# One add per item: moving gathered-row adds, block selection and gate products in an attention loop

## The chip, the cores and the metric

The kernel runs on one core of one Trainium2 chip. The metric is the device time of one execution in microseconds (us). The engines named are TensorE (PE), VectorE (DVE), ScalarE (ACT), GpSimd (POOL) and SyncE, whose queue (SPq) issues most transfers.

## The reference

Layer norm, then two branches on the same normed tokens, both added to the input. The attention branch picks key blocks per query from compressed keys, and attends to them plus a window; the feed-forward branch sends each token to 6 of 32 experts and adds a shared expert.

```python
xn = _layernorm(x)                      # x: 16 x 512 x 256, fp32
x = x + attn(xn) + ffn(xn)
# attn: 16 heads of 16; per query the 8 best of 16 blocks of 32 keys,
# or the last 128 keys; exact softmax over them; W_o
scores = where((in_top8_block | local_window) & causal, q @ k.T * SCALE, -inf)
out = softmax(scores) @ v @ W_o.T
# ffn: 6 experts per token out of 32, weighted, and a shared expert
routed[t] = sum_k weight[t, k] * expert_out[t, k]     # k = 0..5
shared = (silu(xf @ Wg.T) * (xf @ Wu.T)) @ Wd.T
```

## The kernel before, in words

The program has four parts in order: a front (norm, routing, rotated keys), attention on batches 0 to 7 (half 0), the experts, attention on batches 8 to 15 (half 1). Half 0 also scatters token rows to the experts on GpSimd; half 1 also gathers the expert rows back on GpSimd, and VectorE adds them.

Each half works on 16 units: one batch and 8 of its 16 heads. A stage (`stage(u)`, u from -1 to 15) overlaps three units: the row maxima of unit u+1, the exponentials of unit u, and the preparation of unit u+2 (rotated queries, block scores, block selection). A stage has 20 items (NI). Per item TensorE writes one bank of scores for the maxima (`score_max`) and one for the exponentials (`score_exp`); VectorE reduces the first (`maxima`), ScalarE reads the second. There are two banks of each, so `score_max` of item i starts only when `maxima` of item i-2 is done. All else (values, output projection, the shared expert's gate products, transposes) is written in between, at fixed item numbers, in each engine's own program. Each engine runs its program strictly in that written order, and semaphores tie them together. Even stages (first head group of a batch) also carry values, the output projection of the batch before and the gate products; odd stages also carry the transposes of a later batch's tokens.

Block selection of unit u+2 on VectorE: `top_blocks` (MAX8), `mark_blocks` (MATCH_REPLACE8), `block_bias` (thresholds; `sbias` is its first result, then `spart`). TensorE transposes `sbias` (`selection`), ScalarE copies it to `selT`, SyncE's queue stores it to memory and loads it back into the stacked queries of the next stage.

Gathered rows: for each tile of 128 tokens GpSimd issues six indirect gathers (`gather`, L1067) into one of three buffers; VectorE adds the six weighted rows (L1615). The order alternates four tiles that an earlier half left in memory (`total`, in even stages) and four of the running batch (`part`, in odd stages). Before it gathers tile n, GpSimd waits until tile n-3 is summed; where tile n-2 is a `total` tile it first stores that one, which needs it summed, and loads the next `total`. All four adds of a stage stand at items 4, 12, 13, 18 (`ADDS`), six instructions each.

The transposes and products of TensorE other than scores go through two banks (`psA`) in a fixed order; a product can start when the one two places before has been read.

Of the kernel before, what the change touches and what calls it, by code (L numbers as in the profile page):

```python
# [12 lines left out]
ALU = mybir.AluOpType  # L13
# [7 lines left out]
TB = S // P  # L21
# [697 lines left out]
ADDS = (4, 12, 13, 18)  # L719
# [16 lines left out]
def attention(nc, x, xn_d, xs_d, part_d, y_d, out, ks_all, A, K, half):  # L736
# [5 lines left out]
    with ctx:  # L742
# [349 lines left out]
        def _(pe):  # L1092
# [161 lines left out]
            def stage(u):  # L1254
# [3 lines left out]
                for i in range(NI):  # L1258
# [55 lines left out]
        def _(act):  # L1314
# [74 lines left out]
            def stage(u):  # L1389
# [3 lines left out]
                for i in range(NI):  # L1393
# [8 lines left out]
                    if i == 13:  # L1402
                        if prep:
                            selection(u + 2)
                        if exps:
                            copy_out(u, 0)
                    if i == 14 and even:
                        gate(b, 0)
                    if i == 15 and c == 1 and b + 2 < BH:
                        tokens_in(b + 2)  # L1410
                    if i == 17 and prep:
                        diagonals(u + 2, 0)
                    if i == 18 and even:
                        gate(b, 1)
# [17 lines left out]
        def _(dve):  # L1432
# [89 lines left out]
            def mark_blocks(u, name, tiles):  # L1522
# [3 lines left out]
                for i in range(n):  # L1526
# [3 lines left out]
                ins.then_inc(free, 1)  # L1530
                settle(b)
                read(f"{name}{c}", b)

            def block_bias(u):
# [4 lines left out]
                                        force[:, :, None, :].broadcast_to((P, 3, HU, NB)), ALU.max).then_inc(s_sb, 1)  # L1539
                step(b, nc.vector.tensor_tensor(bias[:].rearrange("p (t h) j -> p t h j", h=HU), bias[:].rearrange("p (t h) j -> p t h j", h=HU),  # L1540
# [6 lines left out]
            def selection_part(u, part):  # L1547
                if part == 0:
                    top_blocks(u, "sa", (0, 1))
                if part == 1:  # L1550
                    mark_blocks(u, "sa", (0, 1))
                if part == 2:
                    top_blocks(u, "sb", (2,))
                    mark_blocks(u, "sb", (2,))
                if part == 3:
                    block_bias(u)

# [42 lines left out]
            done = [0]  # L1600

            def add_rows(b):
                n = done[0]
                done[0] += 1
                t, own = summed[n]
                r, u, o = n % RG, n // RG, old[n]
                if own:
                    target = part[:, t % TB, :]
                    dve.wait_ge(s_xr, 16 * b + 16)
                else:  # L1610
                    target = total[:, o % 2, :]
                    dve.wait_ge(s_tl[o % 2], 16 * (o // 2) + 16)
                dve.wait_ge(s_gt[r], 16 * TOPK * (u + 1))
                for k in range(TOPK):
                    ins = nc.vector.scalar_tensor_tensor(target, yk[:, r, k, :], K.weights[:, t, k:k + 1], target, ALU.mult, ALU.add)  # L1615
                    if k < TOPK - 1:
                        ins.then_inc(s_as, 1)
                        dve.wait_ge(s_as, (TOPK - 1) * n + k + 1)
                    else:
                        ins.then_inc(s_ad, 1)  # L1620
# [8 lines left out]
            def stage(u):  # L1629
# [3 lines left out]
                for i in range(NI):  # L1633
# [10 lines left out]
                    if 8 <= i < 12 and prep:  # L1644
# [3 lines left out]
                    if i in (15, 16) and even:  # L1648
                        shared(b, 0, i - 15)
                    if i == 17 and exps:  # L1650
                        rows_out(u, 0)
                    if i == 19 and even:
                        for piece in range(2):
                            shared(b, 1, piece)
# [121 lines left out]
```

## Time and profile before

| | us |
|---|---|
| median of 3 runs (lowest, highest) | 2887.14 (2885.72, 2894.32) |
| the profiled execution, its own time | 2893.51 |
| its span | 2891.9 |
| PE busy | 2319.0 (80%) |
| DVE busy | 1754.5 (61%) |
| ACT busy | 973.2 (34%) |
| POOL busy | 1126.5 (39%) |

The page's slices show the parts: the front to about 450 us, half 0 to about 1235, the experts to about 1950, half 1 to the end. Average shares say little here: what matters is, stage by stage, which wait of TensorE ends last. The chain that ended last covers the last 115 us, where it runs along GpSimd's gathers, and then along the output of the last batch.

### The profile page before, as it was taken

Reading aid. Unit: us, or ns where it says so; the run is one execution under the profiler, and the core shown is the slowest. Engines: PE = TensorE matmul, PEld = TensorE weight load, DVE = VectorE, ACT = ScalarE, POOL = GpSimd, SP = SyncE. Lnnn points to the kernel's source line nnn. Section 1 sums busy time; section 2 is a strip of 40 time slices with the busy share of each in tenths; the row PEclk is TensorE's granted clock in tenths of the full one; section 3 lists DMA queues with packets and bytes.
Section 4 is the critical chain, followed back from the end, with each engine's and each line's share of the span. In section 5 each row is a group of like instructions: output and inputs, shape, how many; then the busy total and the mean of one; then the engine's idle time right before and its main releaser. Section 6 shows DMA issues by size and latency. Waiting matters only on the chain. (4 is left out here: it accounts for less than half of the span.)

```text
span 2891.9 us, 50878 instructions
## 1 busy us (share of the span) xinstructions
PE 2319.0 (80%) x15937; PEld 1771.1 (61%) x15938; DVE 1754.5 (61%) x5929; ACT 973.2 (34%) x2190; POOL 1126.5 (39%) x1384
## 2 busy tenths in 40 slices
PE   2676636888888888929999999994888887887886
PEld 1455424566656655629999999983555565565564
DVE  5656568756665666404553333337777777777764
ACT  1111102444444444412333333321443343343443
POOL 0000016766666650004443333331436446445444
PEclk9667756999999999969999999995998999998998
DMA  5112146666666664155555555546666666656652
GB/s 149 66 66 88 66 138 176 177 180 182 178 172 178 170 154 80 37 230 161 169 170 171 168 170 170 170 151 137 145 133 136 141 137 139 142 127 138 131 129 77
DMA packets 283103, 411.96 MB, mean 142 GB/s; under 512 B 42234, under 2 KB 201859, under 8 KB 282028
## 3 DMA queue, kind: packets, MB, share of 16 engines
q1 hardware_dynamic: 182094, 223.00, 31.3%
q0 software_dynamic: 43824, 119.60, 15.1%
q10 hardware_dynamic: 57010, 67.19, 6.6%
q8 instruction: 90, 1.47, 0.2%
q14 instruction: 85, 0.70, 0.1%
HBM read 238.39 MB, written 172.43 MB: 142 GB/s over the span
## 5 line engine op out<-in xcount | busy, mean ns | idle before, releaser
L1172 PE MATMUL psS_h<-kst_h,qst_h 128*128 128x512 f32 (+3 forms) x1024 | 437.4, 447 | 86.1 <-DVE m_h L1578 52.0
L648 POOL COPY wtile<-w_gate_up 128x512 f32 x416 | 256.9, 647 | 605.8 <-PE psG L616 384.5
L1578 DVE TENSOR_REDUCE m_h<-psS_h 128x1 f32<-128x512 f32 (+2 forms) x768 | 365.2, 504 | 194.3 <-PE psS_h L1177 182.1
L1031 POOL DMA_INDIRECT xs_d<-xns_h,idx_h x384 | 385.5, 1004 | 205.4 <-issue 112.4
L1067 POOL DMA_INDIRECT yk_h<-y_d,gidx_h x384 | 378.8, 987 | 119.1 <-issue 108.9
L616 PE MATMUL psG<-xT,wtile 128*128 128x128 f32 x3328 | 407.4, 276 | 0.0
L1191 PE MATMUL psS_h<-qst_h,kst_h 128*128 128x512 f32 (+3 forms) x1024 | 397.7, 411 | 3.0 <-ACT p0T_h L1383 1.4
L1383 ACT ACTIVATE p1T_h<-psS_h 128x512 f32<-128x512 f32 x384 | 230.7, 603 | 498.4 <-PE psS_h L1196 496.2
L616 PEld LDWEIGHTS psG<-xT,wtile 128*128 128x128 f32 x3328 | 389.7, 193 | 0.5 <-DVE xT L684 0.4
L1172 PEld LDWEIGHTS psS_h<-kst_h,qst_h 128*128 128x128 f32 x1024 | 217.0, 212 | 127.4 <-DVE m_h L1578 62.4
L690 DVE TENSOR_TENSOR hT<-gate,psG 128x256 f32<-128x256 f32 x208 | 87.7, 421 | 298.1 <-ACT gate L660 298.1
L1383 ACT ACTIVATE p0T_h<-psS_h 128x512 f32<-128x512 f32 x256 | 151.7, 596 | 319.0 <-PE psS_h L1196 316.9
L1356 ACT ACTIVATE diag_h<-const_b_h,spart_h 128x128 bf16<-128x128 bf16 x768 | 236.2, 390 | 0.0
L1177 PE MATMUL psS_h<-const_b_h 128*128 128x128 bf16 x1024 | 233.2, 236 | 0.0
L1196 PE MATMUL psS_h<-const_b_h 128*128 128x128 bf16 x1024 | 225.5, 230 | 0.0
L684 DVE COPY xT<-psX 128x512 f32<-128x512 f32 x208 | 143.4, 689 | 118.0 <-PE psX L605 117.9
L626 PE MATMUL psY<-w_down,hT 128*128 x832 | 214.1, 380 | 0.1
L1191 PEld LDWEIGHTS psS_h<-qst_h,kst_h 128*128 128x128 f32 x1024 | 210.3, 205 | 5.9 <-ACT p1T_h L1383 2.4
L660 ACT ACTIVATE gate<-psG 128x256 f32<-128x256 f32 x208 | 79.9, 384 | 348.4 <-PE psG L616 348.4
L1175 PE MATMUL psS_h<-const_b_h,diag_h 128*128 128x128 bf16 x768 | 186.6, 243 | 0.0
L1194 PE MATMUL psS_h<-diag_h,const_b_h 128*128 128x128 bf16 x768 | 182.9, 238 | 0.0
L1572 DVE TENSOR_REDUCE m_h<-psS_h 128x2 f32<-128x512 f32 x128 | 87.8, 686 | 143.7 <-PE psS_h L1177 143.5
(178 smaller groups left out, 4035.3 us busy)
## 6 DMA issues: line engine op xcount, KB each, us to landing
xrow<-xs_d SPq DMA_DIRECT2D x208, 256.0 KB, 2.7
y_d<-yrow ACTq DMA_DIRECT2D x208, 256.0 KB, 2.1
kst_h<-k_split SPq DMA_DIRECT2D x256, 128.0 KB
qst_h<-q_split SPq DMA_DIRECT2D x256, 128.0 KB
k_split<-ksp SPq DMA_DIRECT2D x64, 256.0 KB
q_split<-split_h SPq DMA_DIRECT2D x64, 256.0 KB, 2.3
xin<-in_x SPq DMA_DIRECT2D x16, 512.0 KB, 6.2
xn_d<-xnorm SPq DMA_DIRECT2D x16, 512.0 KB, 4.6
```

What stands on the lines that cost most here:

```text
L616: ins = nc.tensor.matmul(psG[:, d, m, P * i:P * i + P], wtile[:, (j - 1) % R, i, k, I * m:I * m + I], xT[:, d, i, k, :], start=(k == 0), s ...
L626: ins = nc.tensor.matmul(psY[:, d, D * i:D * i + D], hT[:, d, P * i:P * i + P], w_down[:, bass.ds(e, D)], start=True, stop=True)
L648: nc.gpsimd.tensor_copy(wtile[:, j, i], w_all[:, :, bass.ds(cols["v"][2 * j + i], 2 * I)]).then_inc(s_wt[i], 1)
L1031: nc.gpsimd.indirect_dma_start(xs_d, bass.IndirectOffsetOnAxis(ap=idx[:, c, t, k:k + 1], axis=0), xns[:, c, t, :], None).then_inc(s_sc[c], 16)
L1067: nc.gpsimd.indirect_dma_start(yk[:, r, k, :], None, y_d, bass.IndirectOffsetOnAxis(ap=gidx[:, r, k:k + 1], axis=0)).then_inc(s_gt[r], 16)
L1172: nc.tensor.matmul(psS[:, j, at:at + n], qst[c][:, h, P * t:P * t + P], kst[c][:, h, 0:n], start=True, stop=False)
L1177: ins = nc.tensor.matmul(psS[:, j, at + n - P:at + n], ident_b, caus_qk, start=False, stop=True)
L1191: nc.tensor.matmul(psS[:, j, at:at + n], kst[c][:, h, P * t:P * t + P], qst[c][:, h, P * t:S], start=True, stop=False)
L1196: ins = nc.tensor.matmul(psS[:, j, at:at + P], ident_b, caus_kq, start=False, stop=True)
L1356: ins = nc.scalar.activation(diag[:, c, at, :], ident_b, ACT.Copy, scale=spart[:, c, at:at + 1])
L1383: nc.scalar.activation(out, src, ACT.Exp, scale=float(HD) ** -0.5).then_inc(s_sF[j], 1)
L1578: ins = nc.vector.tensor_reduce(m[:, heads[0], t:t + 1], psS[:, j, at:at + n], AX.X, ALU.max)
```

## The change

Order only: no arithmetic is added or taken away.

- The gathered rows are added one at a time: 24 adds a stage, add e at item 20e/24 rounded down (two at items 0, 5, 10 and 15, one at each other item), instead of 4 x 6 at items 4, 12, 13, 18.
- The block selection on VectorE runs in seven pieces at items 8 to 13 and 15, instead of four at items 8 to 11. Its last two instructions (`edge_bias`) come apart from `block_bias` and go to item 15.
- TensorE's `selection` moves from item 12 to 15, ScalarE's copy of it from 13 to 15.
- The gate products move: first pair from item 13 to 15, second from 17 to 19; their readers on ScalarE from 14 and 18 to 16 and the stage's end, on VectorE from 15, 16 and 19 to 17, 18 and the end.
- In odd stages the token transposes move from item 14 to 16 (ScalarE's copies 15 to 17), the next queries' product from 17 to 18. ScalarE's first scaled diagonals move from 17 to 18.

```diff
-ADDS = (4, 12, 13, 18)
@@ TensorE, stage
-                    if i == 12 and prep:
-                        selection(u + 2)
-                    if i == 13:
-                        if maxs:
-                            max_rows(u + 1, 0)
+                    if i == 13 and maxs:
+                        max_rows(u + 1, 0)
+                    if i == 15:
+                        if prep:
+                            selection(u + 2)
                         if even:
                             gates(b, 0)
-                    if i == 14 and c == 1 and b + 2 < BH:
-                        tokens_in(b + 2)
                     if i == 16 and exps:
                         to_rows(u, 0)
-                    if i == 17:
-                        if even:
-                            gates(b, 1)
-                        elif u + 3 < units:
-                            queries(u + 3)
+                    if i == 16 and c == 1 and b + 2 < BH:
+                        tokens_in(b + 2)
+                    if i == 18 and not even and u + 3 < units:
+                        queries(u + 3)
+                    if i == 19 and even:
+                        gates(b, 1)
@@ VectorE
-            def mark_blocks(u, name, tiles):
+            def mark_blocks(u, name, tiles, lo, hi):
...
-                for i in range(n):
+                for i in range(lo, hi):
...
+            def edge_bias(u):
+                b, c = divmod(u, 2)
+                dve.wait_ge(s_sb, u + 1)
...
+                if part in (1, 2):
+                    mark_blocks(u, "sa", (0, 1), HU * (part - 1), HU * part)
+                if part == 3:
                     top_blocks(u, "sb", (2,))
+                if part == 4:
+                    mark_blocks(u, "sb", (2,), 0, HU)
+                if part == 5:
                     block_bias(u)
+                if part == 6:
+                    edge_bias(u)
...
+            def add_row(b, n, k):
...
+                if k == 0:
+                    if own:
+                        dve.wait_ge(s_xr, 16 * b + 16)
                     else:
+                        dve.wait_ge(s_tl[o % 2], 16 * (o // 2) + 16)
+                    dve.wait_ge(s_gt[r], 16 * TOPK * (u + 1))
+                else:
+                    dve.wait_ge(s_as, (TOPK - 1) * n + k)
+                ins = nc.vector.scalar_tensor_tensor(target, yk[:, r, k, :], K.weights[:, t, k:k + 1], target, ALU.mult, ALU.add)
...
-                    if i in ADDS and exps and half == 1:
-                        add_rows(b)
+                    if exps and half == 1:
+                        for e in range(TB * TOPK):
+                            if NI * e // (TB * TOPK) == i:
+                                add_row(b, TB * u + e // TOPK, e % TOPK)
```

VectorE, half 1, an even stage before the change, from item 9's marks to the second group of adds (`rep` marks, `sbias` is what TensorE transposes, `total` are the adds, `m` the maxima of an item):

```order
L1527 MATCH_REPLACE rep_h<-top8a_h,psA_h 128x23 x16
L1578 TENSOR_REDUCE m_h<-psS_h 128x1
L1520 MAX top8a_h<-psA_h 128x8 x8
L1527 MATCH_REPLACE rep_h<-top8a_h,psA_h 128x23 x8
L1578 TENSOR_REDUCE m_h<-psS_h 128x1
L1536 TENSOR_SCALAR bias_h<-rep_h 128x384
L1537 TENSOR_SCALAR bias_h<-bias_h 128x384
L1538 TENSOR_TENSOR sbias_h<-bias_h,force_h 128x384
L1540 TENSOR_TENSOR bias_h<-bias_h,edge_h 128x384
L1544 TENSOR_REDUCE spart_h<-bias_h 128x24
L1578 TENSOR_REDUCE m_h<-psS_h 128x1 x2
L1615 SCALAR_TENSOR_TENSOR total_h<-yk_h,weights,total_h 128x256 x6
```

The same engine and stage after it, from item 10 to `sbias` at item 13:

```order
L1583 TENSOR_REDUCE m_h<-psS_h 128x1
L1524 MATCH_REPLACE rep_h<-top8a_h,psA_h 128x23 x8
L1620 SCALAR_TENSOR_TENSOR total_h<-yk_h,weights,total_h 128x256 x2
L1583 TENSOR_REDUCE m_h<-psS_h 128x1
L1517 MAX top8a_h<-psA_h 128x8 x8
L1620 SCALAR_TENSOR_TENSOR total_h<-yk_h,weights,total_h 128x256
L1583 TENSOR_REDUCE m_h<-psS_h 128x1 x2
L1524 MATCH_REPLACE rep_h<-top8a_h,psA_h 128x23 x8
L1620 SCALAR_TENSOR_TENSOR total_h<-yk_h,weights,total_h 128x256
L1583 TENSOR_REDUCE m_h<-psS_h 128x1 x2
L1534 TENSOR_SCALAR bias_h<-rep_h 128x384
L1535 TENSOR_SCALAR bias_h<-bias_h 128x384
```

Between two maxima there now stands a piece of selection and one or two adds, never sixteen marks or six adds.

TensorE, the same stage, before: the end of item 12 with the transposes of `sbias`, then item 13's maxima scores.

```order
L1191 MATMUL psS_h<-qst_h,kst_h 128x512
L1194 MATMUL psS_h<-diag_h,const_b_h 128x128
L1196 MATMUL psS_h<-const_b_h 128x128
L1152 MATMUL psA_h<-ident_attn_h,sbias_h 128x128 x3
L1172 MATMUL psS_h<-kst_h,qst_h 128x384
L1175 MATMUL psS_h<-const_b_h,diag_h 128x128
```

After: the end of item 15, the same transposes, and the first gate products (`wsg`, `wsu`) right behind them.

```order
L1190 MATMUL psS_h<-qst_h,kst_h 128x384
L1193 MATMUL psS_h<-diag_h,const_b_h 128x128
L1195 MATMUL psS_h<-const_b_h 128x128
L1190 MATMUL psS_h<-qst_h,kst_h 128x128
L1195 MATMUL psS_h<-const_b_h 128x128
L1151 MATMUL psA_h<-ident_attn_h,sbias_h 128x128 x3
L1104 MATMUL psA_h<-xTa_h,wsg_h 128x512 x2
L1104 MATMUL psA_h<-xTa_h,wsu_h 128x512 x2
L1171 MATMUL psS_h<-kst_h,qst_h 128x512
```

The transposes stand three items later on TensorE, `sbias` two items later on VectorE.

## Rows read from the trace of the kernel before

**Rows 1.** Windows of ten stages: length, busy PE, PEld, DVE, ACT, POOL, clock.
```profile
584.90:1076.20 491.30, 426.84 (x3094) 297.26 (x3092) 313.00 (x1250) 220.69 (x521) 321.66 (x333) 0.94 0.65 176
2130.70:2684.40 553.70, 451.35 (x3094) 313.18 (x3091) 422.49 (x1491) 221.16 (x521) 268.55 (x320) 0.91 0.63 137
```

**Rows 2.** Waits, 495 to 1130 us: total, times, longest.
```profile
PE psA_h L1152 <- DVE sbias_h L1538: 39.9, 13, 3.2
```

**Rows 3.** Waits, 2000 to 2850 us.
```profile
PE psA_h L1152 <- DVE sbias_h L1538: 44.6, 15, 3.0
...
PE psS_h L1172 <- DVE m_h L1578: 34.6, 20, 2.9
...
PE psA_h L1105 <- DVE shT_h L1480: 21.6, 15, 3.9
...
DVE total_h L1615 <- DMA yk_h<-y_d,gidx_h: 10.0, 6, 2.8
```

**Rows 4.** Timeline of TensorE, half 0: start, length, line, idle before and its releaser.
```profile
868.89 1.94 PE L1105 MATMUL psA_h<-xTa_h,wq_h 128*128 128x512 f32 x4
...
910.68 0.90 PE L1152 MATMUL psA_h<-ident_attn_h,sbias_h 128*128 128x128 f32 x3 [3.02 <-DVE sbias_h L1538]
...
912.25 0.78 PE L1191 MATMUL psS_h<-qst_h,kst_h 128*128 128x512 f32 x1
...
913.91 2.96 PE L1105 MATMUL psA_h<-xTa_h,wsg_h 128*128 128x512 f32 x4
...
919.49 0.47 PE L1172 MATMUL psS_h<-kst_h,qst_h 128*128 128x512 f32 x1
```

**Rows 5.** Timeline of VectorE, half 1, an odd stage (starts at 2523.50).
```profile
2523.50 0.69 DVE L1578 TENSOR_REDUCE m_h<-psS_h 128x1 f32<-128x512 f32 x1
2524.11 0.68 DVE L1488 TENSOR_TENSOR r_h<-psA_h,cos_h 128x512 f32<-128x512 f32 x1
...
2541.85 0.67 DVE L1572 TENSOR_REDUCE m_h<-psS_h 128x2 f32<-128x512 f32 x1
...
2545.11 0.69 DVE L1578 TENSOR_REDUCE m_h<-psS_h 128x1 f32<-128x512 f32 x1
...
2548.65 0.35 DVE L1536 TENSOR_SCALAR bias_h<-rep_h 128x384 f32<-128x384 f32 x1
...
2549.90 0.55 DVE L1540 TENSOR_TENSOR bias_h<-bias_h,edge_h 128x384 f32<-128x384 f32 x1
```

**Rows 6.** Timeline of TensorE, the same odd stage.
```profile
2554.43 1.07 PE L1113 MATMUL psA_h<-ident_attn_h,xnb_h 128*128 128x128 f32 x8
...
2568.78 1.06 PE L1220 MATMUL psO_h<-p0T_h,vsb_h 128*32 128x512 f32 x8 [0.73 <-issue]
```

**Rows 7.** Timeline of ScalarE, the same odd stage.
```profile
2552.28 0.47 ACT L1346 CAST selT_h<-psA_h 128x384 fp32r<-128x384 f32 x1
...
2557.32 1.07 ACT L1325 COPY xTa_h<-psA_h 128x512 f32<-128x512 f32 x2
```

**Rows 8.** Timeline of GpSimd, half 1: an even stage, then a gather under adds.
```profile
2497.88 0.58 POOL L1074 DMA_DIRECT2D out<-total_h  x1 [13.38 <-DVE total_h L1615]
...
2503.57 1.01 POOL L1067 DMA_INDIRECT yk_h<-y_d,gidx_h  x1 [0.31 <-issue]
...
2530.98 1.15 POOL L1067 DMA_INDIRECT yk_h<-y_d,gidx_h  x1 [0.30 <-issue]
```

**Rows 9.** Timeline of VectorE, the even stage of rows 8.
```profile
2512.89 3.09 DVE L1615 SCALAR_TENSOR_TENSOR total_h<-yk_h,weights,total_h 128x256 f32<-128x256 f32 x6 [2.25 <-DMA yk_h<-y_d,gidx_h]
```

**Rows 10.** Landing times: the store of `selT`, then its load (sel_bias).
```profile
DMA to landing us min/median/max: 1.9/2.3/5.9
...
DMA to landing us min/median/max: 1.9/3.1/9.2
```

**Rows 11.** Timeline of GpSimd at the end: first gather of the third-last tile.
```profile
2843.84 0.99 POOL L1067 DMA_INDIRECT yk_h<-y_d,gidx_h  x1 [0.27 <-POOL gidx_h L1060]
```

**Rows 12.** Timeline of VectorE at the end: adds of the last tile.
```profile
2869.07 3.09 DVE L1615 SCALAR_TENSOR_TENSOR part_a_h<-yk_h,weights,part_a_h 128x256 f32<-128x256 f32 x6 [4.14 <-DMA yk_h<-y_d,gidx_h]
```

More of the change, by code:

```diff
@@ L1401, in stage @@
                         output_columns(b - 1, (i - 3) // 2)
[L1402 to L1407, printed above, removed]
+                    if i == 13 and exps:
+                        copy_out(u, 0)
+                    if i == 15 and prep:
+                        selection(u + 2)
+                    if i == 16 and even:
                         gate(b, 0)
-                    if i == 15 and c == 1 and b + 2 < BH:
+                    if i == 17 and c == 1 and b + 2 < BH:
                         tokens_in(b + 2)
-                    if i == 17 and prep:
+                    if i == 18 and prep:
                         diagonals(u + 2, 0)
-                    if i == 18 and even:
-                        gate(b, 1)
+                if even:
+                    gate(b, 1)
                 if exps:
@@ L1529, in mark_blocks @@
                         count(ins)
-                ins.then_inc(free, 1)
-                settle(b)
-                read(f"{name}{c}", b)
+                if hi == n:
+                    ins.then_inc(free, 1)
+                    settle(b)
+                    read(f"{name}{c}", b)
             def block_bias(u):
@@ L1608, in add_rows @@
                     target = part[:, t % TB, :]
-                    dve.wait_ge(s_xr, 16 * b + 16)
                 else:
                     target = total[:, o % 2, :]
[L1612 to L1618, printed above, removed]
-                    else:
-                        ins.then_inc(s_ad, 1)
+                if k == 0:
+                    if own:
+                        dve.wait_ge(s_xr, 16 * b + 16)
+                    else:
+                        dve.wait_ge(s_tl[o % 2], 16 * (o // 2) + 16)
[3 more added lines that the diff above has]
+                ins = nc.vector.scalar_tensor_tensor(target, yk[:, r, k, :], K.weights[:, t, k:k + 1], target, ALU.mult, ALU.add)
+                ins.then_inc(s_as if k < TOPK - 1 else s_ad, 1)
             def from_zero(b):
@@ L1643, in stage @@
                         output(b - 1, (i - 7) // 2)
-                    if 8 <= i < 12 and prep:
+                    if 8 <= i < 14 and prep:
                         selection_part(u + 2, i - 8)
@@ L1647, in stage @@
                         max_rows(u + 1, 0)
-                    if i in (15, 16) and even:
-                        shared(b, 0, i - 15)
+                    if i == 15 and prep:
+                        selection_part(u + 2, 6)
+                    if i in (17, 18) and even:
+                        shared(b, 0, i - 17)
                     if i == 17 and exps:
                         rows_out(u, 0)
-                    if i == 19 and even:
-                        for piece in range(2):
-                            shared(b, 1, piece)
-                    if i in ADDS and exps and half == 1:
-                        add_rows(b)
+                    if exps and half == 1:
+                        for e in range(TB * TOPK):
+                            if NI * e // (TB * TOPK) == i:
+                                add_row(b, TB * u + e // TOPK, e % TOPK)
+                if even:
+                    for piece in range(2):
+                        shared(b, 1, piece)
                 if exps:
@@ L1662, in _ @@
             block_keys(0, 0)
-            for piece in range(4):
+            for piece in range(7):
                 selection_part(0, piece)
```

9 lines of the change are left out of this document (removed).

## The prediction, made before the result was known

> **What bounds the kernel now.** I read the windows first: ten stages take 491.3 us in half 0 and 553.7 in half 1, so a pair (even and odd) takes 98.3 and 110.7. TensorE is busy 87% and 82% of them, VectorE 64% and 76% [rows 1]. Neither fills its stage, so the two wait for each other. Half 1 has the same matmuls, 12.4 us more a pair, and VectorE's 48 adds, 24.7 us at 3.09 for six [rows 9]: half of the adds' time was hidden, half was not.
>
> The waits say where. In both halves the largest wait of TensorE is for `sbias` at its transposes: 39.9 us in 13 stages, 44.6 in 15, 3.0 each [rows 2, 3]. TensorE wants `sbias` after item 12, when it runs up to two items ahead of VectorE, and VectorE must first finish marks, item 11 and three bias steps. In half 1 come 34.6 us for a bank whose maxima stand behind six adds, and 21.6 us for the reader of the gate products [rows 3].
>
> A wait costs twice. After the 3.02 us one a 512-column score matmul takes 0.78 us; 7 us later it takes 0.47. Four gate matmuls take 2.96, where four of the same shape took 1.94 [rows 4]. The granted clock is at 1.2 GHz there, at 2.4 GHz later; over ten stages it is 0.94 and 0.91 of full [rows 1].
>
> **Durations.** In place, start to start, a maxima step of one row takes 0.61 us (2523.50 to 2524.11 [rows 5]); with a two-row item at about the same, 14 items' maxima take 8.8. Item 9's maxima and sixteen marks take 3.26 (2541.85 to 2545.11), so eight marks 1.3. `sbias` is ready about 1.3 us after item 11's maxima end: the three bias steps start at 2548.65, and the next instruction at 2549.90 [rows 5]. Six dependent adds take 3.09, 0.51 each. A single add with an independent instruction behind it isn't shown; the nearest rows are those same steps of VectorE, which follow each other 0.08 before the former's end (0.69 long, 0.61 apart), so an add of 0.49 would hold the engine 0.40. The bound from the other side is 0.51, or more if each waits out its semaphore. I take 0.40, and 0.90 for two: 10.0 us a stage instead of 12.3. TensorE needs about 1.05 us for an item's two score groups at full clock (two of 0.47, and the small ones behind them).
>
> **Half 0, even stage.** No adds here. After: VectorE has item 13's maxima behind it and then 1.3 us of bias; TensorE meanwhile does item 15's scores, 1.05. About 0.3 of the 3.02 wait is left: -2.7. The stretch at half clock goes: four gate matmuls 1.0, and the scores and transposes of two items about as much: -2.2. The second gate products, now in item 19, need VectorE's reader in item 18 and wait 0.5 more than before: +0.5. ScalarE's copy of `sT` frees the bank of the second product about when the first is written: 0. Sum -4.4.
>
> **Half 0, odd stage.** The same wait, -2.85; half clock over about 2.5 us of work, -0.8. The queries' product needs the tokens' copies on ScalarE. It had three items between transposes and product, now two, and the copies come behind item 17's exponential (0.6): 1.07 [rows 7] more, against one item of TensorE, 1.05. So it waits 0.8: +0.8. Sum -2.85. ScalarE's diagonals (moved by one item) are inside item 19's time, and are needed in the next stage.
>
> Seven pairs (stages 0 to 13): 7 x 7.25 = **-51**. Stage -1 has no exponentials and is VectorE's; its selection comes out 2 us later: +2 for both halves. Stages 14 and 15 have no selection: 0.
>
> **Half 1, odd stage.** Here VectorE sets the pace until item 14. Its work from the stage's start: 14 maxima 8.8, rotation of the next queries 3.5 (six steps like that at 2524.11), block keys 0.45, the max rows 1.3, selection up to `sbias` 8.0 (MAX8 2.3, marks 4.0, bias 1.35, gaps), adds 0 to 16 with three doubles 7.1, item 14 itself 0.7: 29.9 us. Then TensorE: item 16 1.05, row transposes 0.6, token transposes 1.07 [rows 6], items 17 and 18 2.1, so 34.8; the copies end at 35.6; queries 1.94 at full clock [rows 4]; item 19 1.05; the last exponential and 0.73 of start [rows 6] make 39.3 for the first value product. It now starts at 2568.78, 45.3 after the stage's start [rows 5, 6]. -6.0.
>
> **Half 1, even stage.** Up to item 15 as in half 0 (VectorE is idle there while TensorE does values, output and gates). The new question is the gather. Tile 3 of the stage needs tile 1 summed: GpSimd stores it, waits, loads, gathers six times. From the store at 2497.88 to VectorE's adds, which wait 2.25 for that gather, at 2512.89 it is 15.0 us [rows 8, 9]; with a store that lands sooner about 12.4. Tile 1 is now complete in item 9, at 26.2 us of the stage, and tile 3 begins in item 15, at about 40.0: 13.8 us for 12.4 to 15. A stall of 0 to 1.3. Items 17 and 18 carry maxima, gate reader, rows out and adds, so the second gate products wait 1.0 to 2.5 and run from about 46.5 to 50.5; values to 53; queries 1.94; transposes. The stage then takes 55.7 to 57.2, 56.4 in the middle. The even stage before is the pair less the odd: 110.7 - 49.3 = 61.4. -5.0. The pair is -11; seven pairs: **-77**.
>
> On the gathers the Trainium skill has a rule against this change, SBUF — State Buffer, Who interferes with whom: a VectorE instruction with two SBUF inputs and a GpSimd instruction that reads SBUF shut each other out for a whole instruction. The adds have two. Ahead of it the row: a gather under six adds took 1.15, one in the same stages 1.01 [rows 8], 0.14 more. By the row six gathers are up to 0.9 longer, inside the stall above, and the sum stays. By the rule each could wait out an add, 6 x 0.49 = 2.9 us a tile (an estimate from that page's rule and the add's length), some 2 us of stall in 8 even stages, and the sum would be 16 us smaller.
>
> **The end.** The last three tiles' gathers start at 2843.84 in one row, about 8.5 each, and the last adds come at 2869.07 [rows 11, 12]. They wait for stage 14's last tile, summed now in item 19 and not behind stage 15's start. GpSimd, idle by then, starts the third-last some 5 us earlier against the end of stage 14: -5. Rows-out of stage 15's first group falls among the last adds: +0.7.
>
> **Sum.** -51 + 2 - 77 - 5 + 0.7 = -130. From the execution's own 2893.5 us that is 2763; it lies 6.4 above the median of the runs, 2887.1. At the median's level: **2757 us**.
>
> **Rivals.**
> *The gathers take it back.* The buffer of a tile is held for five items instead of one group. If every even stage of half 1 stalls 2.3 us at tile 3, that goes on as before into the wait of the queries' product (21.6 us in all [rows 3]) and half clock: 5 us a stage. 8 x 5 = 40: 2797. For: 10.0 us of that wait exist today [rows 3] at items 12 to 18, six apart as now 9 to 15. Against: tile 1 is now complete before the gates, and tile 2 gets 12 us more than it needs.
> *Spreading gives nothing.* If VectorE's items in half 1 just lengthen wherever the adds go, only half 0's 51 and nothing in half 1 remain: 2887 - 51 = 2836. For: VectorE's 422 of 554 us [rows 1]. Against: it is idle 131 us of them, the adds shorten, and the `sbias` wait of half 1 doesn't hang on the adds, which come behind it.
> *Slower: half clock.* TensorE's work at full clock is 451.35 x 0.91 / 5 = 82 us a pair [rows 1], of it some 34 in the odd stage, which has no values, output or gates. In half 1 VectorE's pace would leave TensorE 30% idle in each of items 0 to 14 there, in small pieces. If that holds the clock at 1.2 GHz, an odd stage takes 2 x 34 = 68 us, not 49.3: +19 x 7 = +131. With half 0's -51 and the even stages' -35: 2887 - 86 + 131 = 2932. It decides from the point where the mean clock of an odd stage of half 1 is below 34 / 49.3 = 0.69. Against: once slow, TensorE is full again, and the row at 919.49 shows it back at 0.47 after 7 us of work [rows 4].
> *The selected rows come late.* `selT` leaves three items later. Store and load take 2.3 and 3.1, at most 5.9 and 9.2 [rows 10]. Before, its copy ended at 2552.75 [rows 7], 20 us ahead of the next stage; now about 12 to 13. Only the two longest together (15.1) are late, by some 3: 28 x 3 = 84 if always: 2757 + 84 = 2841. In SP's queue it also stands ahead of the maxima's load, which is needed no sooner.
>
> **How the numbers follow.** My forecast (2715 to 2780) 0.66; gathers take it back (2780 to 2812) 0.15; spreading gives nothing or the rows come late (2812 to 2878) 0.10; slower by half clock 0.04; within the measurement 0.02; better than 2715, if nearly all of the 85 and 56 us of waits go and the clock rises to full, 0.03. What can be told from no change is 0.3%, 8.7 us. Faster 0.94, same 0.02, slower 0.04. The range is 2715 to 2815. Its low end: the known waits gone, 84.5 + 56.2 [rows 2, 3], and 1 us of half clock in 28 stages, -170. Its high end: single adds at 0.51, 16 x 0.11 x 14 = 25 less; 2 us of gather stall in 8 stages, 16 less; 0.5 us more at the moved waits of 28 stages, 14 less; so -75.
>
> **What would show it.** Right: the `sbias` wait under 0.6 us a stage in both halves; pairs of stages at 91 and 99.5 us; mean clock of the windows up to 0.97; single adds 0.4 apart from their follower; a few waits of 0 to 1.5 us for gathers at the first add of a fourth tile; the wait of gate products at 1 to 2 us. Wrong: `sbias` still waited for; pairs in half 1 over 105; an odd stage of half 1 with a clock under 0.8; waits for the load of `sel_bias` at a stage's start.

## The result: 2814.5 us, a ratio of 0.974 to the kernel before

| | before | after |
|---|---|---|
| median of 4 runs, us | 2890.73 | 2814.5 |
| lowest and highest | 2885.72, 2902.25 | 2803.11, 2819.7 |
| profiled execution, its span | 2893.5, 2891.9 | 2803.11, 2801.4 |
| ratio to before, 95% interval | | 0.9743 [0.9714, 0.9771] |

The kernel is faster by 76 us in the medians; 130 were forecast. The measured time lies beyond the 2715 to 2780 us to which most of the chance was given, and at the very end of the range that went to 2815. The profiled run of the changed kernel is the fastest of its four, 11 us under their median, so differences of traces come out somewhat larger (90.5 us of span) than those of the medians. Kernels are compared by ratio below, since the kernel before itself gave 2882 to 2891 us from one group of runs to the next.

Windows of the changed kernel: first the fourteen stages 0 to 13 of half 0 and of half 1, then the ten stages that [rows 1] show of before (length, busy PE, PEld, DVE, ACT, POOL, clock, DMA share, GB/s). The DMA share is the sum of the packets' times over that of 16 engines, so it can pass 1.

```profile
495.30:1115.50 620.20, 564.90 (x4281) 390.53 (x4278) 433.09 (x1749) 306.38 (x726) 378.56 (x391) 0.99 0.67 177
1972.20:2705.90 733.70, 604.06 (x4281) 413.02 (x4278) 567.34 (x2085) 307.62 (x725) 384.04 (x448) 0.93 0.66 144
...
576.10:1026.80 450.70, 410.65 (x3093) 284.98 (x3092) 310.56 (x1250) 219.31 (x521) 295.80 (x307) 0.98 0.69 183
2071.60:2598.70 527.10, 435.26 (x3093) 298.82 (x3090) 406.33 (x1490) 220.94 (x521) 273.32 (x320) 0.95 0.66 144
```

The same fourteen stages of the kernel before:

```profile
495.70:1171.30 675.60, 586.54 (x4280) 407.14 (x4280) 436.55 (x1748) 308.03 (x726) 376.82 (x390) 0.94 0.62 162
2028.20:2792.60 764.40, 621.84 (x4282) 431.02 (x4280) 590.04 (x2084) 307.70 (x725) 376.92 (x448) 0.91 0.63 137
```

Half 0 gave 55.4 us over its seven pairs (forecast 51), half 1 only 30.7 (forecast 77). A pair takes 450.7 / 5 = 90.1 us in half 0 (forecast 91.0, before 98.3) and 527.1 / 5 = 105.4 in half 1 (forecast 99.5, before 110.7). So what has to be explained is half 1; pairs over 105 were the prediction's own sign of being wrong. Measured by the start of VectorE's first maxima of each stage, its even stages 2 to 12 went from 61.0 to 60.9 us, where 56.4 was forecast, and its odd stages 1 to 13 from 49.3 to 44.9, where 43.2 was. Of the 46 us that half 1 fell short, some 35 are in the even stages and 11 in the odd ones.

Waits of the changed kernel in half 0, 495 to 1100 us (total, times, longest): the wait for `sbias` of [rows 2], 39.9 us, is gone.

```profile
PE psS_h L1171 <- DVE m_h L1583: 17.5, 20, 1.4
...
PE psA_h L1104 <- DVE shT_h L1477: 4.0, 7, 0.6
...
PE psA_h L1104 <- ACT xTa_h L1323: 3.3, 6, 0.6
...
PE psA_h L1151 <- DVE sbias_h L1536: 1.2, 5, 0.3
```

Half 1, 2000 to 2770 us, against [rows 3]:

```profile
PE psS_h L1171 <- DVE m_h L1583: 86.6, 64, 7.3
...
DVE total_h L1620 <- DMA yk_h<-y_d,gidx_h: 39.4, 8, 6.6
...
PE psB_h L1236 <- DVE mT_h L1571: 15.7, 7, 2.3
...
PE psA_h L1151 <- DVE sbias_h L1536: 0.4, 2, 0.3
```

Here too `sbias` is no longer waited for (44.6 before). But VectorE's wait for gathered rows went from 10.0 us to 39.4, and TensorE's for maxima from 34.6 to 86.6: VectorE stands at the adds of tile 3 in the even stages from 2 on (3.0 to 5.2 us in stages 2 to 12, 4.5 in the mean, and 5.9 in stage 14), and TensorE behind it. The eighth wait, 6.6 us, is at tile 2 of stage 0.

The stage with the longest of the six waits, stage 10, starts at 2491.61. GpSimd: the store of tile 1, the load of tile 3's part, the first and the last of tile 3's six gathers.

```profile
2519.03 0.58 POOL L1073 DMA_DIRECT2D out<-total_h  x1 [3.25 <-DVE total_h L1620]
...
2521.37 0.56 POOL L1063 DMA_DIRECT2D total_h<-part_d  x1 [1.55 <-DMA out<-total_h]
2522.23 1.01 POOL L1066 DMA_INDIRECT yk_h<-y_d,gidx_h  x1 [0.30 <-issue]
...
2528.95 0.95 POOL L1066 DMA_INDIRECT yk_h<-y_d,gidx_h  x1 [0.31 <-issue]
```

VectorE at item 15, where tile 3's first two adds stand:

```profile
2537.41 1.01 DVE L1620 SCALAR_TENSOR_TENSOR total_h<-yk_h,weights,total_h 128x256 f32<-128x256 f32 x2 [5.24 <-DMA yk_h<-y_d,gidx_h]
```

TensorE, whose next bank stands behind those adds:

```profile
2539.07 0.69 PE L1171 MATMUL psS_h<-kst_h,qst_h 128*128 128x384 f32 x1 [4.83 <-DVE m_h L1583]
```

From the store to the adds it is 18.4 us; the forecast allowed 12.4 to 15.0, by [rows 8, 9]. The issue of the gathers is little longer than before (2522.23 to 2529.90, 7.7 us, against 7.3). The landing is: 7.5 us from the end of the last one to the adds, and 5.3 to 7.5 in stages 2 to 12. In the stage of [rows 8, 9], by the same two points (2510.9, 2512.89), it was 2.0, and 1.9 to 2.0 in all six stages of before.

What lay beside it is in SyncE's queue and in the DMA share, 5 us at a time. The changed kernel: loads of keys and queries, and the windows of the gather.

```profile
2520.58 1.86 SPq L937 DMA_DIRECT2D kst_h<-k_split  x4
2522.48 1.83 SPq L944 DMA_DIRECT2D qst_h<-q_split  x4
```

```profile
2524.00:2529.00 5.00, 3.61 (x24) 2.60 (x25) 4.84 (x26) 2.43 (x5) 3.78 (x5) 1.00 1.06 160
2529.00:2534.00 5.00, 5.00 (x28) 2.93 (x26) 3.10 (x6) 1.09 (x2) 3.52 (x5) 1.00 1.06 166
```

The kernel before, under tile 3's gather and just ahead of it:

```profile
2495.00:2500.00 5.00, 5.00 (x18) 2.52 (x17) 4.74 (x11) 1.46 (x3) 0.80 (x2) 0.86 1.02 147
...
2505.00:2510.00 5.00, 4.51 (x19) 2.29 (x17) 2.00 (x6) 2.34 (x7) 3.78 (x5) 1.00 0.44 126
```

The burst is in both. Before the change it lay ahead of tile 3's gather, which began at 2503.57 [rows 8]; with tile 1 summed earlier, the gather moved into it. What the burst meets is late in either kernel: before, that was the store of tile 1, for whose landing GpSimd waited 2.5 to 4.0 us, where it now waits 1.6.

### The profile page after: what moved, and what is told of

It reads as the page before. It is cut to its first block and busy times, and to the rows that moved or that the text cites. A ratio compares the mean times of both kernels' runs of the same rounds, so it can differ in the third digit from the quotient of the medians.

```text
span 2801.4 us, 50897 instructions
## 1 busy us (share of the span) xinstructions
PE 2286.5 (82%) x15937; PEld 1740.1 (62%) x15938; DVE 1726.3 (62%) x5929; ACT 971.5 (35%) x2190; POOL 1134.4 (40%) x1384
## 5 line engine op out<-in xcount | busy, mean ns | idle before, releaser
L1171 PE MATMUL psS_h<-kst_h,qst_h 128*128 128x512 f32 (+3 forms) x1024 | 425.0, 436 | 139.3 <-DVE m_h L1583 117.0
L1171 PEld LDWEIGHTS psS_h<-kst_h,qst_h 128*128 128x128 f32 x1024 | 210.4, 205 | 185.9 <-DVE m_h L1583 106.7
L1018 POOL DMA_DIRECT2D xns_h<-xn_d x16 | 13.0, 811 | 414.4 <-POOLq L34 414.4
```

What stands on the lines that cost most here:

```text
L1171: nc.tensor.matmul(psS[:, j, at:at + n], qst[c][:, h, P * t:P * t + P], kst[c][:, h, 0:n], start=True, stop=False)
```

## The experiments

Half 0 and half 1 are pairs of stages, us, read from windows of ten stages as above, in one trace each. Two kernels of the same ratio, the change and part_late, differ by 2.0 us in half 1, so a difference of that size between two traces shows nothing by itself.

| run | ratio to before, 95% | half 0 | half 1 |
|---|---|---|---|
| before | 1 | 98.3 | 110.7 |
| the change | 0.9743 [0.9714, 0.9771] | 90.1 | 105.4 |
| adds_only | 0.9992 [0.9972, 1.0012] | 98.3 | 108.8 |
| sel_only | 0.9846 [0.9814, 0.9878] | 90.0 | 112.6 |
| part_late | 0.9746 [0.9719, 0.9773] | 90.2 | 107.4 |
| small_loads | 0.9597 [0.9564, 0.9631] | 89.7 | 101.7 |
| late_t3 | 0.9609 [0.9577, 0.9641] | 89.9 | 101.4 |
| early | 0.9536 [0.9508, 0.9565] | 89.9 | 102.4 |
| early_odd | 0.9548 [0.9513, 0.9583] | 89.9 | 101.8 |
| early_sel_only | 0.9652 [0.9619, 0.9686] | 89.8 | 106.0 |
| tail_adds | 0.9484 [0.9455, 0.9514] | 89.8 | 96.2 |
| early_tail | 0.9415 [0.9385, 0.9446] | 89.7 | 95.9 |
| sel_unsplit | 1.0085 [1.0052, 1.0118] | 100.3 | 114.0 |

### One part at a time: adds_only and sel_only

adds_only is the kernel before with the adds spread as in the change. sel_only is the changed kernel with

```diff
-                    if exps and half == 1:
-                        for e in range(TB * TOPK):
-                            if NI * e // (TB * TOPK) == i:
-                                add_row(b, TB * u + e // TOPK, e % TOPK)
+                    if exps and half == 1 and i in (4, 12, 13, 18):
+                        for k in range(TOPK):
+                            add_row(b, TB * u + (4, 12, 13, 18).index(i), k)
```

> The kernel before with the adds spread one per item and nothing else. Half 0 unchanged (pairs 98.3 us). Theory: the adds take 10 instead of 12.3 us a stage, odd stages gain 2 to 4 us, even stages nothing or lose, because the fourth tile's gather is late and the sbias wait stays: 2865 to 2890 us. Rival (spreading is the gain in half 1): half 1 pairs under 106, 2850 to 2862 us.

> Selection, gates and transposes at their new items, the gathered rows added in groups of six at items 4, 12, 13, 18 as before. Half 0 is that of the changed kernel, pairs of stages at 90 us, 58 us less in all. Theory (the spread adds bring the gather of tile 3 into a burst of transfers, which takes back what they save in even stages): half 1 gains the selection wait in both stages and keeps the odd stage's waits behind six adds, pairs at 104 to 106, 2795 to 2820 us. Rival (spreading the adds is what gained in half 1, the selection wait there would come back behind the adds at items 12 and 13): pairs at 108 or more, 2820 to 2840 us.

Alone the spread adds give nothing that can be told, and the moved selection and gate products give 1.5%; together 2.6%. adds_only came out at 2880 us, as its theory said. Half 0 has no adds, and sel_only reaches the whole of its gain. In half 1 the theory on sel_only was wrong: its pairs are longer than before (112.6), as the rival had it. The odd stages have most of their gain from the spread adds (49.3 us before, 45.7 in adds_only, 50.4 in sel_only, 44.9 with both). The even ones gain in no one of the three (61.0 before, 62.5, 62.0, 60.9). With the adds alone, the wait for `sbias` grew (62.9 us in 15 stages, 4.2 each). With the selection alone, the six-add groups of items 12 and 13 now stand inside the selection. And VectorE waits for tile 3 in all eight even stages of sel_only too, 29.9 us (10.3 in the longest), with the adds still at item 18: spreading them isn't the only way into a late gather. TensorE of sel_only in an odd stage of half 1, at items 13 and 14:

```profile
2495.36 0.77 PE L1171 MATMUL psS_h<-kst_h,qst_h 128*128 128x512 f32 x1 [3.13 <-DVE m_h L1583]
...
2500.20 0.79 PE L1171 MATMUL psS_h<-kst_h,qst_h 128*128 128x512 f32 x1 [2.19 <-DVE m_h L1577]
```

### What lies beside the gather: part_late and small_loads

part_late moves two of SyncE's transfers, the store of the finished part and the load of the next, from ahead of the key loads to behind the first selection load. small_loads leaves everything where it is and makes the key and query loads of half 1 small. From unit 2 on each brings 2 of its 16 partitions, an eighth of the bytes (16 KB for 128), and the scores are computed from old rows, so it leaves out what the reference needs and serves as a probe alone:

```diff
+                few = HD if half == 0 or u < 2 else 2
                 for r in range(4):
-                    sp.dma_start(kst[c][HD * r:HD * r + HD, 4 * g:4 * g + 4, :].bitcast(F32),
-                                 ks_d[b, c, r // 2, 4 * g:4 * g + 4].rearrange("h d t -> d h t")).then_inc(s_st[c][g], 16)
+                    sp.dma_start(kst[c][HD * r:HD * r + few, 4 * g:4 * g + 4, :].bitcast(F32),
+                                 ks_d[b, c, r // 2, 4 * g:4 * g + 4].rearrange("h d t -> d h t")[0:few]).then_inc(s_st[c][g], 16)
```

> The changed kernel, but in even stages the queue of SyncE stores the finished batch and loads the next residual (512 KB each) after the selected rows' first load, not ahead of the key and query loads. Theory (the gather of tile 3 lands late because it shares the DMA engines with this burst, 1.0 of about 2.3 MB): the wait of VectorE at item 15 of the even stages of half 1 falls from 4.5 us to 2.5 or less, 15 to 25 us less in all, 2788 to 2800. Rival (the gather is late by itself: GpSimd issues it more slowly under single adds, or the adds' own chain): the wait stays over 4 us and the time at 2805 to 2820.

> The changed kernel, but in half 1 the loads of key and query rows of units 2 to 15 bring 2 partitions of each 32 instead of all (the computation goes on with old rows; leaves out their exchange), so that about 1 MB less is moved beside the gather of tile 3 and as much again after it. Theory of the burst (the rows of tile 3 land 5.3 to 7.1 us after the last gather because the loads of keys and queries lie in the same stretch): they land after 2 to 3.5 us, VectorE's wait at item 15 falls from 4.5 to 1 to 2 us, time 2785 to 2795. Rival (it is the gather's own length, the late start, or the store and load of parts): landing still above 5 us, wait above 4 us, time within 8 us of 2812.

In part_late the sum came out the same (VectorE's wait 39.7 us, 8 times, against 39.4), but not its parts. The rows of tile 3 land 2.4 to 4.6 us after the last gather, not 5.3 to 7.5. In exchange the key loads, with nothing ahead of them in SyncE's queue, start 1.9 to 3.5 us earlier in the stage and meet the store of tile 1: in stages 2 to 12 GpSimd waits 4.7 to 5.2 us for its landing, not 1.6, and the gathers begin 6.4 to 6.8 us after that store, not 3.2. The load that stands behind this wait, in stage 8:

```profile
2423.78 0.56 POOL L1064 DMA_DIRECT2D total_h<-part_d  x1 [4.74 <-DMA out<-total_h]
```

The rival's numbers came out, but its reason, a gather that is late by itself, isn't what the rows show. And this run doesn't clear the part's transfers; it shows that the burst delays whatever link of the chain lies in it. Without most of the key and query bytes the wait is 10.4 us in 3 places, 6.0 of it in stage 14 (the rows land 2.0 us after the last gather there, but item 15 comes early), which loads no keys or queries in either kernel and so keeps its wait (5.9 in the changed kernel); the ratio falls from 0.974 to 0.960 (2768 us, where 2785 to 2795 were expected), and the pair from 105.4 to 101.7. Windows of small_loads under tile 3's gather, for the two of the changed kernel above:

```profile
2500.00:2505.00 5.00, 3.94 (x45) 2.49 (x34) 4.87 (x36) 3.17 (x9) 2.74 (x4) 1.00 0.61 187
2505.00:2510.00 5.00, 3.71 (x23) 2.40 (x23) 4.81 (x19) 1.80 (x4) 3.87 (x4) 1.00 0.41 121
```

The share of DMA time is 0.41 to 0.61 instead of 1.06. The gathers are issued by GpSimd and the loads by SyncE, and the loads still delayed the gathers. That agrees with what the Trainium skill says in DMA: Bandwidth & Descriptors, Issuing engines are not separate DMA queues: transfers of all queues run on the same sixteen DMA engines. Whether it is these engines or the memory behind them that was short, no run here tells apart.

### The gather's start and the adds' place: early, late_t3

early issues the gathers of tile n ahead of the store of tile n-2, which they don't need (their buffer is that of tile n-3). `load_part` is the load that stood in `gather`. A fourth gather buffer would be another way to an earlier start, but four don't fit: they need 24576 bytes of each partition, and 20928 are free.

```diff
-                    if n >= 2:
-                        store(n - 2)
                     gather(n)
+                    if n >= 2:
+                        store(n - 2)
+                    load_part(n)
```

late_t3 leaves the gather late, and puts tile 3's six adds of even stages at the stage's end.

> The changed kernel with one edit on GpSimd's queue in half 1: the gathers of tile n are issued before the store of tile n-2 and the load of tile n's part, so that they wait for the adds of tile n-3 alone (whose buffer they take) and not for those of tile n-2, the landing of its store and the load. In even stages tile 3's rows are then there some 10 us sooner. Theory A (the late gather of tile 3 holds the even stages of half 1): VectorE's wait of 4.5 us at item 15 is gone, an even stage goes from 61.0 to 57 or 58 us, 8 stages give 24 to 32 us, time 2780 to 2790. Rival B (TensorE is held by its own rows and by the other waits, VectorE has the time to spare): the wait goes, the stage stays within 1 us, time within 8 us of 2812.

> The changed kernel with one edit of the order: in even stages of half 1 the six adds of tile 3 stand at the stage's end, four before and two after the second gate products' VectorE part, instead of one at each of items 15 to 19 (two at 16). The gather starts as late as before. Theory A (VectorE standing still at item 15 is what delays the maxima and so TensorE at item 16): TensorE's wait of 3.8 us there goes; the adds (6 x 0.48 us) come where VectorE otherwise waits 3 us for the gate products; an even stage loses 3 to 4 us, time 2781 to 2791. Rival B (TensorE would be held there anyway): within 8 us of 2812. Rival C (the adds at the end delay the next stage, whose gathers wait for the buffer): slower than 2812.

Both give what the gather took, each from its own side: 0.9536 and 0.9609, pairs of 102.4 and 101.4 us. Both are faster than their theories said (2752 and 2769 us, where 2780 to 2790 and 2781 to 2791 were expected). That they and small_loads come out together, by three different edits, shows the late landing of tile 3 to be what held the even stages. In early VectorE no longer waits for gathered rows in stages 0 to 13; its two waits for them (5.5 us) are those of the last two tiles, behind stage 15's items. An even stage of it takes 57.3 us by the starts of maxima, an odd one 45.0. By the two traces early is 34 us shorter than the changed kernel in half 1, 27.0 of them in stages 0 to 13 (733.7 against this row's 706.7).

```profile
1962.10:2668.80 706.70, 595.77 (x4281) 409.85 (x4280) 568.29 (x2086) 307.28 (x725) 380.02 (x445) 0.95 0.67 148
```

The medians differ by more, 62 us. Beside the 34, 10 lie ahead of half 1, in parts that the edit leaves alone; 11 come from the profiled run of the changed kernel being that much under its median, and 7 from that of early being over its. How much of those 28 belongs to the gather can't be told from one trace each.

### The table of adds: early_odd, tail_adds, early_tail, early_sel_only

Each of the first three takes its order from a table, item of each of the 24 adds, in which 20 is the stage's end; in even stages four of those stand ahead of the second gate reader and two behind. early_odd moves tile 3 of odd stages to items 17, 17, 18, 18, 19, 19. early_sel_only is sel_only with the early gathers. tail_adds and early_tail share this one, late gathers in the first and early ones in the second:

```diff
+PLACE = ((4, 4, 5, 5, 6, 6, 7, 7, 7, 8, 8, 9, 10, 11, 12, 13, 14, 16, 20, 20, 20, 20, 20, 20),
+         (2, 3, 4, 5, 6, 6, 7, 7, 8, 9, 11, 12, 14, 16, 16, 17, 18, 19, 20, 20, 20, 20, 20, 20))
```

> Early gathers (as in the run early) and another table for the adds of half 1: none at the items with a rotation or where VectorE already has an edge bias, row sums or marks; tiles 0 to 2 at items 4 to 16 of even stages and 2 to 19 of odd ones, tile 3 at the stage's end. Theory (the items' heavy spots are what is left: TensorE waits 0.9 and 1.2 us at items 11 and 13 of even stages, 0.9 more for the maxima rows, 1.1 before item 18 of odd ones): another 2 to 4 us a pair below the run early, 2755 to 2775. Rival (the adds only change their place, VectorE's total holds the half): within 8 us of the run early.

> The changed kernel with the other table for the adds of half 1 (tiles 0 to 2 at items 4 to 16 of even stages and 2 to 19 of odd ones, none at the heaviest items; tile 3 at the stage's end), the gathers as late as in the changed kernel. Theory (a gather that starts late costs only where an add stands before it has landed: in even stages it now has till the stage's end): the ratio to the kernel before is that of early_tail, 0.9415, within 0.004. Rival (the gather of tile 1 of the odd stages now waits for tile 3's adds at the end of the even ones, and the adds from item 6 on for it): a new wait of 1 to 4 us in each odd stage, ratio 0.945 to 0.952.

> As the run early, but in odd stages of half 1 the adds of tile 3 stand two each at items 17, 18 and 19, none at items 15 and 16. Theory (what the forecast of the odd stages missed, 44.9 against 43.2 us, is TensorE's wait of 1.1 us before item 18 for the maxima of item 16, behind the edge bias and two adds of item 15): odd stages 0.8 to 1.5 us shorter than the 45.0 of the run early, 8 stages, ratio 0.9495 to 0.9515. Rival (the adds are only put off, and the next stage begins as late): odd stages within 0.3 us, ratio 0.9536 within 0.002.

> The selection and the gate products moved, the adds in groups of six at items 4, 12, 13 and 18 as before, and the gathers early. Theory (the groups themselves cost, beside the gather: TensorE waited 3.5 us at item 13 and 2.5 us at item 14 behind six adds each in the run sel_only): a pair of stages of half 1 at 105 to 110 us against 112.6 with the late gathers, ratio 0.970 to 0.980. Rival (only the late gather made the groups dear): as the run early, pair 102.3 us, ratio 0.954.

early_tail is the fastest kernel of this study, 0.9415, 5.9% under before and 3.4% under the changed kernel; 2755 to 2775 us were expected, and it took 2718. By the waits, its gain over early comes from adds that fill a wait which VectorE has anyway: at the end of a stage it waits for TensorE's rows before it can divide them. From 2000 us on (to 2770, 2740 and 2690) that wait is 54.9 us, 15 times, in the changed kernel, 53.6, 16 times, in early, and in early_tail:

```profile
DVE rs_h L1598 <- PE psB_h L1235: 23.1, 16, 2.2
```

Six adds of 0.5 us moved there; odd stages went from 45.0 to 41.9. The table moves the other adds too, and the two weren't tried apart. tail_adds has the same pair of stages, 96.2 (its VectorE waits 0.7 us for gathered rows in most even stages), but not the ratio of early_tail, as the theory had it; it loses its 0.7% in the first even stage of half 1 (56.2 against 48.0 us, with a wait of 8.0 for tile 2) and after the last one (99.2 against 89.4 from the last unit's first maxima to the end), not in odd stages as the rival said.

The theory of early_odd was wrong. With no add at items 15 and 16, its odd stages still take 45.0 to 45.4 us, but for one of 43.8 and the last, 42.8 (43.7 in early); the ratio is that of early. The wait before item 18 was not what held them, as the point on odd stages below says. early_sel_only (ratio 0.9652, between its theory and its rival) shows both prices: 106.0 against the 102.4 of early is what the groups cost beside the gather, and 106.0 against the 112.6 of sel_only what the late gather cost there.

### The seven pieces: sel_unsplit

VectorE selects in the four old pieces, at items 8 to 11, TensorE and ScalarE stay at their new items:

```diff
-                    if 8 <= i < 14 and prep:
-                        selection_part(u + 2, i - 8)
+                    if 8 <= i < 12 and prep:
+                        for part in ((0,), (1, 2), (3, 4), (5, 6))[i - 8]:
+                            selection_part(u + 2, part)
```

> The changed kernel, but VectorE selects the blocks in the four pieces of the kernel before at items 8 to 11, not in seven at items 8 to 13 and 15; TensorE's and ScalarE's part of the selection at the changed kernel's items. Theory (the gain of half 0 comes from the selection that is ready before TensorE transposes it, not from the small pieces): half 0 within 5 us of the changed kernel's 652 us for 15 stages, half 1 3 to 10 us longer since the pieces are longer beside the adds; ratio 0.976 to 0.980. Rival (the seven pieces carry it): half 0 back by 25 us or more, ratio above 0.985.

The rival was right, and by more than it said: this kernel is slower than before, and half 0 falls back to 100.3 us a pair. Yet `sbias` is not waited for here either. In an even stage of half 0 TensorE runs the transposes and the four and four gate matmuls of item 15 at 1020.46 to 1025.4, the first of them at half clock. VectorE, done with its heavy items, has nothing left and waits for them:

```profile
1025.78 0.69 DVE L1583 TENSOR_REDUCE m_h<-psS_h 128x1 f32<-128x512 f32 x1 [5.30 <-PE psS_h L1176]
```

while just before, at items 13 and 14, TensorE had waited for VectorE, which came from its marks and bias steps of items 9 to 11:

```profile
1013.18 0.44 PE L1171 MATMUL psS_h<-kst_h,qst_h 128*128 128x384 f32 x1 [1.76 <-DVE m_h L1583]
...
1016.49 0.58 PE L1171 MATMUL psS_h<-kst_h,qst_h 128*128 128x256 f32 x1 [1.70 <-DVE m_h L1583]
```

Behind the second wait a 256-column matmul takes 0.58 us, where the same shape takes 0.36 in the changed kernel (967.38). There the same gate matmuls run at 971.15 to 974.8, and VectorE's wait at the same item is

```profile
975.21 0.69 DVE L1583 TENSOR_REDUCE m_h<-psS_h 128x1 f32<-128x512 f32 x1 [0.95 <-PE psS_h L1176]
```

The banks between the two engines hold an item or two. A heavy item of TensorE (3.7 to 5 us) is covered only if VectorE still has work in hand when it comes. With the selection in pieces up to item 15 it has; with all of it done by item 11 each engine waits for the other in turn: TensorE for maxima 47.5 us in half 0, against 17.5, and at a clock of 0.91 over ten stages, against 0.98.

```profile
582.00:1083.30 501.30, 439.88 (x3093) 302.74 (x3093) 315.23 (x1250) 221.28 (x521) 316.35 (x328) 0.91 0.64 171
```

Moving the gate products without splitting the selection is worth less than nothing, and splitting it by itself was not tried.

## Why the prediction was right in half 0 and wrong in half 1

**The waits of half 0: right.** `sbias` 1.2 us in all, pairs at 90.1 against 91.0, clock at 0.98. The second gate products wait 0.56 us (0.5 forecast), the queries' product 0.55 (0.8). The reason given was incomplete: the forecast took the pieces as the means by which `sbias` comes early enough, and priced the vanished wait. sel_unsplit has no such wait and no gain. What made the sum right is that the wait went without another one in its place, and that hangs on the pieces.

**The price of an add: right.** In an odd stage of half 1 a maxima step follows a single add by 0.40, and two adds by 0.92; 0.40 and 0.90 were taken.

```profile
2586.75 1.01 DVE L1620 SCALAR_TENSOR_TENSOR part_a_h<-yk_h,weights,part_a_h 128x256 f32<-128x256 f32 x2
2587.67 0.68 DVE L1583 TENSOR_REDUCE m_h<-psS_h 128x1 f32<-128x512 f32 x1
2588.27 0.47 DVE L1620 SCALAR_TENSOR_TENSOR part_a_h<-yk_h,weights,part_a_h 128x256 f32<-128x256 f32 x1
2588.67 0.75 DVE L1583 TENSOR_REDUCE m_h<-psS_h 128x1 f32<-128x384 f32 x2
```

**Half 1, even stage: this step failed.** The forecast was "a stall of 0 to 1.3" at tile 3's gather. It was 3.0 to 5.2 us in stages 2 to 12, 4.5 in the mean. The start was about right (in stage 10 the store of tile 1 at 27.4 us, forecast 26.2; item 15 at 40.6, forecast 40.0). The chain's length was not: it took 18.4 us in stage 10, and 16.2 to 18.4 in the six. Its upper end, 15.0, was read from one instance, in which the DMA share was 0.44, and taken for the new place too. The forecast was right that the store would land sooner (2.5 us less from store to first gather); the issue took 0.3 more, and the landing of the rows 5.5 more. With a landing of 2.0 the chain would have been 12.9 us, inside the 13.1 that it had. Of the missing 4.5 us of the even stage (60.9 against 56.4) early gives back 3.6, late_t3 5.0 and small_loads 4.0. Early's 57.3 is still 0.9 over the forecast, and a term that was left out has that size, though no run tried it by itself: the adds of items 0 and 1 stand ahead of the max rows, and TensorE's wait for them goes from 1.41 to 2.32.

```profile
2469.82 0.63 PE L1241 MATMUL psB_h<-ident_attn_h,on_h 128*128 128x128 f32 x4 [2.32 <-DVE mT_h L1576]
```

That row is early's. The rival "the gathers take it back" had the mechanism, with a stall of 2.3 us and twice its size as the price. The stall was twice as long and cost about its own length, 3.6 to 5.0, not double: the clock stayed at 0.93 to 0.95 over the stages. The rule of the Trainium skill, SBUF — State Buffer, Who interferes with whom, was the wrong reason to fear the gathers: issued under single adds, the six of tile 3 take 7.7 us against 7.3 before, within the 0.9 that the row allowed, and the 2.9 estimated from the page isn't seen.

**Half 1, odd stage: too short by 1.7 us.** Item 14 is done 29.6 us into the stage (forecast 29.9). The queries' product starts at 36.4 and the first value product at 40.2 (forecast 35.6 and 39.3; the stage starts at 2553.78): 0.9 of the 1.7. Most of the rest, 0.7, is a slip in the forecast's base: the 6.0 was read in a stage of 50.0 us, that of [rows 5, 6], and taken off the mean of 49.3. From the first value product to the stage's end it is 4.7 us in both kernels.

```profile
2590.19 1.96 PE L1104 MATMUL psA_h<-xTa_h,wq_h 128*128 128x512 f32 x4 [0.42 <-ACT xTa_h L1323]
...
2594.02 1.06 PE L1219 MATMUL psO_h<-p0T_h,vsb_h 128*32 128x512 f32 x8 [0.73 <-issue]
```

As for the 0.9, the forecast said that VectorE sets the pace until item 14 and TensorE from there. VectorE doesn't idle ahead of its maxima at items 9 to 18 of these stages, so it sets the pace nearly to the end. early_odd bears on it: taking adds off items 15 and 16 and giving them to 17 to 19 changes nothing, while moving six adds out of the stage's items altogether, into the wait behind them (early_tail), gives 3 us.

**The ends.** Stage -1 was 1.6 and 2.1 us shorter, not 1 longer. From the last unit's first maxima to the end it took 95.5 us against 99.3, 3.8 less; 5 - 0.7 was forecast.

**The other rivals.** Half clock: the windows of half 1 stand at 0.93 to 0.95, above before. Selected rows late: TensorE's waits for the load of `sel_bias` are 8.6 us, twice in the whole run, as before (8.7, twice), though the median landing of its store rose from 2.3 to 3.1. Spreading gives nothing: it holds for the adds alone (0.9992), not for both edits.

## What to carry to other kernels

When an edit makes a transfer start sooner, look up what is on the DMA engines at its new time, in windows of a few us, before reusing its old landing time; and check whether it waits for something that it doesn't need. When two engines pass buffers of an item or two to each other, a heavy item of the one must meet work in hand on the other; a wait that goes is a gain only if none comes in its place. Here the adds, which can stand almost anywhere, did best in a wait that every variant has, the one for the row sums at a stage's end, and not evenly between the items.

## What was not expected of the hardware

The same six gathers of 128 rows, issued over the same 7.3 to 7.7 us, landed 2.0 us after the last one with a DMA share of 0.44 around them, and up to 7.5 us after it with a share of 1.06. The issue on GpSimd shows hardly anything of this; only the wait of the reader does.
